# Small products of a batch divided over the two column halves of TensorE's array, and moved

**Trace summary.** How to read it: one execution, slowest core, us unless ns; L and a number is a source line. 1 busy time by engine, 2 the same in 40 slices (tenths; PEclk the granted TensorE clock), 3 DMA queues, 4 the chain that set the end, 5 groups by cost and what they waited for, 6 DMA issues and landing times.

```text
span 369.4 us, 7950 instructions
## 1 busy us (share of the span) xinstructions
PE 347.6 (94%) x2690; PEld 167.6 (45%) x2690; DVE 270.9 (73%) x583; ACT 199.8 (54%) x404; POOL 132.8 (36%) x201
## 2 busy tenths in 40 slices
PE   3889999999999999999999999799999999999985
PEld 2665335445545545545545655445454333333321
DVE  3221966979989989989999999968735467666662
ACT  0124547547657657567567678665855333445310
POOL 7042120644643643652652653724605600000000
PEclk9999999999999999999999999999989999999999
DMA  6999650910900900900000000000000011110012
GB/s 149 221 218 206 137 108 2 198 32 30 199 3 18 209 1 4 220 3 0 0 2 3 2 0 2 1 2 2 1 3 0 2 30 28 30 28 13 20 30 57
DMA packets 28991, 20.44 MB, mean 55 GB/s; under 512 B 12280, under 2 KB 28832, under 8 KB 28960
## 3 DMA queue, kind: packets, MB, share of 16 engines
q1 hardware_dynamic: 28352, 19.91, 26.9%
q10 hardware_dynamic: 608, 0.12, 0.2%
HBM read 17.93 MB, written 2.10 MB: 54 GB/s over the span
## 4 chain that ended last, share of the span: by engine, by line
PE 82%; DVE 5%; issue 4%; ACT 4%; POOL 2%; DMA 1%; SPq 0%; DVEq 0%; POOLq 0%; ACTq 0%
PE Sp L1417 13%; PE Sp L1564 7%; PE MM L1701 7%; PE PTB L1429 6%; PE PTB L1679 6%; PE MM L1472 6%; PE MM L1346 6%; PE MM L1349 5%; PE MM L1480 3%; PE MM L1323 2%; PE MM L1327 2%; PE Sp L1295 2%; PE PTB L1395 1%; POOL st L481 1%; PE Sp L1721 1%
## 5 line engine op out<-in xcount | busy, mean ns | idle before, releaser
L1417 PE MATMUL Sp<-eT,G 64*64 64x512 f32 x512 | 64.0, 600 | 0.2 <-issue 0.2
L451 POOL TENSOR_SCALAR_AFFINE_SELECT EP<-EP 128x128 f32<-128x128 f32 x64 | 23.0, 360 | 103.9 <-ACT EP L656 103.9
L593 ACT ACTIVATE PT<-PTB 128x512 f32<-128x512 f32 (+3 forms) x88 | 38.7, 484 | 27.2 <-PE PTB L1429 24.6
L950 DVE TENSOR_SCALAR_CACHE_REDUCE EP<-Sp,sr 128x1024 f32<-128x1024 f32 x32 | 40.3, 1279 | 4.9 <-PE Sp L1417 4.8
L950 DVE TENSOR_SCALAR_CACHE_REDUCE SN<-Sp,sr 128x1024 f32<-128x1024 f32 x32 | 39.9, 1277 | 2.6 <-PE Sp L1417 2.6
L1417 PEld LDWEIGHTS Sp<-eT,G 64*64 64x64 f32 x512 | 18.6, 133 | 30.5 <-issue 30.2
L1244 DVE SCALAR_TENSOR_TENSOR EP<-PTB,negc,PTd 128x512 f32<-128x512 f32 x28 | 19.7, 747 | 14.0 <-PE PTB L1679 14.0
L1472 PE MATMUL MM<-PT,e 128*64 128x512 f32 (+3 forms) x168 | 29.9, 491 | 0.0
L960 DVE SCALAR_TENSOR_TENSOR SN<-SN,EP 128x384 f32<-128x384 f32 (+7 forms) x32 | 27.4, 855 | 3.4 <-POOL EP L451 2.1
L1564 PE MATMUL Sp<-E2T,W1f 64*64 64x512 f32 x224 | 29.8, 628 | 0.0
L960 DVE SCALAR_TENSOR_TENSOR EP<-EP 128x128 f32<-128x128 f32 (+7 forms) x32 | 27.3, 853 | 2.1 <-ACT EP L659 1.9
(11 more groups left out here) (342 smaller groups left out, 687.1 us busy)
## 6 DMA issues: line engine op xcount, KB each, us to landing
XW<-in_x_dram SPq DMA_DIRECT2D x6, 1024.0 KB, 10.3
X<-in_x_dram SPq DMA_DIRECT2D x6, 1024.0 KB, 9.6
out_dram<-xc SPq DMA_DIRECT2D x8, 256.0 KB, 2.6
XW<-in_x_dram SPq DMA_DIRECT2D x2, 576.0 KB, 7.5
X<-in_x_dram SPq DMA_DIRECT2D x2, 576.0 KB, 14.6
XW<-in_x_dram SPq DMA_DIRECT2D x2, 448.0 KB, 11.2
X<-in_x_dram SPq DMA_DIRECT2D x2, 448.0 KB, 14.0
EP<-in_L_tok_W_dram SPq DMA_DIRECT2D x2, 144.0 KB, 3.5
```

Of the source, the lines that this page charges most:

```text
L451: pool.affine_select(out=blk_, in_=blk_, compare_op=ALU.is_ge, fill=0.0, base=0, pattern=[[-1, 128]], channel_multiplier=1).then_inc(tri_d ...
L593: return act.activation(dst, src, ACT.Copy)
L950: dve.tensor_scalar(W4[p % 4], Sp[p % 2][:, :], -SCALE, sr[q][:, place(t), 0:1], ALU.mult, ALU.min, accum_out=negm[q][:, t:t + 1]).then_in ...
L1417: ins = pe.matmul(Sp[p % 2][64 * s:64 * s + 64, CH * c:CH * c + CH], G[q][rows, 128 * t + 64 * s:128 * t + 64 * s + 64], eT[q][rows, :], **ON)
```

**Timings so far.**

- median of 3 runs: 370.95 us (369.96 to 372.1)
- profiled execution: span: 369.4 us
- profiled execution: mean granted TensorE clock: 0.995
- TensorE busy (PE): 347.6 us, 94%
- weight loads (PEld): 167.6 us, 45%
- VectorE busy (DVE): 270.9 us, 73%
- ScalarE busy (ACT): 199.8 us, 54%
- GpSimd busy (POOL): 132.8 us, 36%
- TensorE's share of the chain that ended last: 82%

**Reference program.**

```python
h = tok(x, L0_tok_W)                       # (8, 1024, 64)
h = concat([cls_tok, h], axis=1)
E = layernorm(h)
Q, K, V = E @ WQ.T, E @ WK.T, E @ WV.T
W = Q @ K.T / 8
M = where(W == 0, 0, tril)
x_exp = exp(W - max(W)) * M
A = x_exp / (sum(x_exp) + 1e-9)
h = h + A @ V
feat = mean(layernorm(h), axis=0)          # over the batch
w = softmax(feat @ Wr + br)
h = h + experts(layernorm(h), w)
```

**Patch.** Each value product and each product of the class numbers, which had all 128 columns of the array as weights, becomes two products of 64 columns each (`by_halves`), as do the logits at the end. In the loop the value product of the second four tiles goes behind the transposes of the next batch's tokens and so ahead of the embedding pieces; that of the first four tiles goes behind the last embedding piece, ahead of the next batch's first scores; the class numbers go behind `p_turn(b, 5)`, ahead of the weighted sum, and into another bank. ScalarE's and VectorE's orders follow.

```diff
--- before.py
+++ after.py
@@ -748,17 +748,16 @@
                 g_copies(b + 1, 1 - q)
                 ln2_sq(b - 1)
                 pt_copy(b, 4)
-                sr_copy(b + 1, 1 - q, M1[:, 0:2 * NT])
                 expo(b, q, 6)
                 pt_copy(b, 5)
+                sr_copy(b + 1, 1 - q, Sp[0][:, 0:2 * NT])
                 expo(b, q, 7)
                 if not y_next:
                     h1_wide(1)
 
+                u_copy(b, 0)
                 if y_next:
                     z_copy(b + 2)
-                u_copy(b, 0)
-                if y_next:
                     h_copy(b + 2)
                 pt_copy(b, 6)
                 expo(b + 1, 1 - q, 0, not y_next)
@@ -1078,10 +1077,13 @@
                 mask(b, q, 7)
 
                 ln1_sr(b + 1, 1 - q)
+                if y_next:
+                    o_norm(b, 0)
                 smax(b + 1, 1 - q, 0, not y_next)
                 ln2_e(b - 1)
                 smax(b + 1, 1 - q, 1, not y_next)
-                o_norm(b, 0)
+                if not y_next:
+                    o_norm(b, 0)
                 mask(b + 1, 1 - q, 0, not y_next)
                 if y_next:
                     ln1_centre(b + 2)
@@ -1396,10 +1398,17 @@
                 ins.then_inc(g_ready, 1)
 
             def sr_early(b, q):
-                pe.wait_ge(ot_done, at(2 * (b - 1)))
+                pe.wait_ge(negm_done, at(8 * (b - 1) + 7))
                 for i in range(QG):
-                    ins = pe.matmul(M1[:, 4 * i:4 * i + 4], eT[q][:, 128 * i:128 * i + 128], agT[:, :], **ON)
+                    ins = by_halves(Sp[0], 4 * i, eT[q][:, 128 * i:128 * i + 128], agT[:, :])
                 ins.then_inc(sr_ready, 1)
+
+            def by_halves(bank, col, tokens, rhs):
+
+                for h in range(2):
+                    half = slice(64 * h, 64 * h + 64)
+                    ins = pe.matmul(bank[half, col:col + rhs.shape[1]], tokens[:, half], rhs, **ON)
+                return ins
 
             def keep_up(bank, n):
 
@@ -1456,8 +1465,6 @@
                 if paired:
                     pe.wait_ge(pt_done, at(NCH * b + (NCH if g else QG)))
                     pe.wait_ge(ot_done, at(2 * b + g))
-                    if g == 0:
-                        pe.wait_ge(sr_done, at(b + 2))
                 elif lo == 0:
                     pe.wait_ge(pt_done, at(NCH * b + (NCH if g else QG)))
                     pe.wait_ge(ot_done, at(2 * b + g))
@@ -1477,7 +1484,7 @@
             def o_group(b, g):
                 pe.wait_ge(u_done, at(3 * b + g + 2))
                 for i in range(QG):
-                    ins = pe.matmul(M1[:, D * i:D * i + D], U2[g][:, 128 * i:128 * i + 128], WVT[:, :], **ON)
+                    ins = by_halves(M1, D * i, U2[g][:, 128 * i:128 * i + 128], WVT[:, :])
                 ins.then_inc(o_ready, 1)
 
             def e2_turn(b, bank, paired=False, e2=e232):
@@ -1607,8 +1614,8 @@
                     pe.wait_ge(h1_done, 2)
                 p_turn(b, 2, paired=True)
                 p_turn(b, 3, paired=True)
+                e_turn_early(b + 1, 1 - q)
                 o_group(b - 1, 1)
-                e_turn_early(b + 1, 1 - q)
                 if not y_next:
                     pe.wait_ge(pt_done, NCH * b + 4)
                     keep_up(PTp[0], 256)
@@ -1620,16 +1627,17 @@
                 score(b, q, 6)
                 score(b, q, 7)
                 p_turn(b, 4, paired=True)
+                p_turn(b, 5, paired=True)
                 sr_early(b + 1, 1 - q)
-                p_turn(b, 5, paired=True)
+                u_group(b, q, 0, paired=True)
                 if y_next:
                     y_piece(b + 2, q, 6)
-                u_group(b, q, 0, paired=True)
-                if y_next:
                     y_piece(b + 2, q, 7)
+                    o_group(b, 0)
                 else:
                     layer1(1, NCH * b + 8)
 
+                pe.wait_ge(sr_done, at(b + 2))
                 score(b + 1, 1 - q, 0, not y_next)
                 score(b + 1, 1 - q, 1, not y_next)
                 if y_next:
@@ -1637,7 +1645,8 @@
                 else:
                     pe.wait_ge(h1_done, 4)
                 p_turn(b, 6, paired=True)
-                o_group(b, 0)
+                if not y_next:
+                    o_group(b, 0)
                 p_turn(b, 7, paired=True)
                 if not y_next:
                     pe.wait_ge(dve_steps, nth("bn_bo", 2))
@@ -1756,7 +1765,7 @@
             p_turn(b, 5, paired=True, down=True)
             pe.wait_ge(u_done, 3 * b + 1)
             for i in range(QG):
-                ins = pe.matmul(M1[:, D * i:D * i + D], UT[:, 128 * i:128 * i + 128], WVT[:, :], **ON)
+                ins = by_halves(M1, D * i, UT[:, 128 * i:128 * i + 128], WVT[:, :])
             ins.then_inc(o_ready, 1)
             pe.wait_ge(negm_done, 8 * NB - 1)
             layer1(4)
@@ -1772,10 +1781,10 @@
             layer1(5)
             pe.wait_ge(act_steps, nth("t_uac", 1))
             for i in range(1, QG):
-                ins = pe.matmul(M0[:, D * i:D * i + D], U2[0][:, 128 * i:128 * i + 128], WVT[:, :], **ON)
+                ins = by_halves(M0, D * i, U2[0][:, 128 * i:128 * i + 128], WVT[:, :])
             ins.then_inc(pe_steps, 1)
             pe.wait_ge(act_steps, nth("t_ubc", 1))
-            pe.matmul(PTp[1][:, 0:D], U2[0][:, 0:128], WVT[:, :], **ON).then_inc(pe_steps, 1)
+            by_halves(PTp[1], 0, U2[0][:, 0:128], WVT[:, :]).then_inc(pe_steps, 1)
             def x_turn(x, bank, first, last):
                 for i in range(first, last):
                     ins = pe.transpose(bank[:, 128 * i:128 * i + 128], x[:, 2 * i:2 * i + 2, :], ident[:, :])
@@ -1800,12 +1809,13 @@
             e2_turn(b - 1, M0)
             layer1(8)
             pe.wait_ge(facc_done, NB)
+            by_halves(PTp[0], 64, f64[:, :], WrB[0:64, 0:NEXP])
             for i in range(QG):
-                pe.matmul(PTp[0][:, 16 * i:16 * i + 16], facc[:, 0, 128 * i:128 * i + 128], WrB[:, :], **ON)
-            pe.matmul(PTp[0][:, 64:72], f64[:, :], WrB[0:64, 0:NEXP], **ON).then_inc(pe_steps, 1)
+                ins = by_halves(PTp[0], 16 * i, facc[:, 0, 128 * i:128 * i + 128], WrB[:, :])
+            ins.then_inc(pe_steps, 1)
             pe.wait_ge(act_steps, nth("q_x7c", 2))
             for i in range(QG):
-                ins = pe.matmul(M1[:, 16 * i:16 * i + 16], XT[:, 128 * i:128 * i + 128], WrB[:, :], **ON)
+                ins = by_halves(M1, 16 * i, XT[:, 128 * i:128 * i + 128], WrB[:, :])
             ins.then_inc(pe_steps, 1)
             layer1(9)
             pe.wait_ge(pool_steps, nth("bn_w2", 1))
```

**After the run.** The edit cost 0.53% of the run time.

| | before | after |
|---|---|---|
| median | 370.96 us, 20 runs | 371.88 us, 20 runs |
| ratio | | 1.0053, 95% interval 1.0033 to 1.0072 |
| profiled execution: span | 369.4 us | 369.7 us |
| mean granted TensorE clock of that execution | 0.995 | 0.998 |

The changed kernel is slower by about half a per cent. The ratio is taken over the fast executions alone and stands for some 2 us, while the two medians lie 0.92 us apart. In the profiled executions the difference is what remains of larger parts: the five loop batches lost 4.5 us, and the ends of the program gave back most of it.

What follows compares the result with a forecast made beforehand. TensorE was taken to bound the batch loop, about 28 us a batch; savings of 1.2 less waits of 1.0 leave 0.2 us a batch, 1 us over five batches: 370.95 - 1.0 = 369.9 us, range 366.5 to 375.0.

Steps and rivals of the forecast that it cites:

- The halves load at the same time: In the loop's three small products: both 64-column halves load weights together, so a group costs about 0.45 us.
- the halves had loaded in turn: Opposite case for the small products: 0.90 us a group, nothing saved, 375 us in all; chance of slower 0.28.
- 1.2 us saved from three groups: Per batch, two value products and the class numbers, from 0.84 or 0.79 us each to about 0.45.
- what the move of the first value product costs: Ahead of the next scores, the moved product was charged only a 0.7 us wait for the copy of U.
- The class numbers' wait: With the class numbers moved, TensorE waits some 0.3 us while ScalarE empties the first turned bank.
- The wait for the copy of U: Ahead of the next scores, the first value product starts at about 174.7; TensorE, there at 173.95, waits 0.7 us.
- The ends: After the loop, the tail's value products and logits may add some tenths of a us to the saving.

**Why the prediction was wrong.**

It forecast 1 us less; the measured ratio of 1.0053 (1.0033 to 1.0072) is about 2 us more. The main cause is the place of the first value product, that of the first four tiles. With it alone put back between `p_turn(b, 6)` and `p_turn(b, 7)`, its halves kept and the ScalarE and VectorE steps that serve it moved with it, the batch fell from 28.91 to 27.94 us, against 27.99 before the change, and the kernel from 371.88 to 367.75 us. Below, turn 4 is `p_turn(b, 4)`, and so on.

- **The halves load at the same time: right, a little too fast.** A group of small products in halves was forecast at 0.45 us. The second value product and the class numbers took 0.51 and 0.49 us from start to start, the first value product 0.61. Products with 64 weight columns in one quarter of the array came every 0.056 us; if the halves had loaded in turn, sixteen times that would be 0.90. The forecast of 1.2 us saved from three groups, 1.1 by its own terms, was 0.9. The Trainium skill says in TensorEngine Tiling (Array Packing), Key Properties: "Different tiles can execute LdWeights and Matmul in parallel"; the 0.51 us agrees. The change of neighbour that the moves buy is small: 0.62 us between products of full width, 0.51 beside the embedding pieces. The Trainium skill says in TensorEngine Tiling (Array Packing), Key Properties, that a change of tiling mode drains the engine; the 0.1 us is in keeping with it, though the wider weight load of the next product lies in the same distance.
- **The step that failed: what the move of the first value product costs.** The sum credited its halving in full, 0.84 to 0.45 us, and charged its move with nothing but a wait for the copy of U. The product had stood between turns 6 and 7, and turn 7 cannot start before ScalarE has copied a bank. Taking it out shortened that stretch from 1.61 to 1.43 us, 0.18 us and not 0.84; a wait of 0.51 us appeared there, which the prediction did not list. In its new place it cost 0.61 us. So 0.43 us were lost where 0.39 were to be gained. With it back the stretch took 1.48 us, 0.05 more than empty.
- **The class numbers' wait: right mechanism, too small.** They too covered a copy. Forecast were 0.3 us of wait; the idle time was 0.58 us, and turn 4 to turn 5 went only from 1.42 to 1.35 us. Turn 5 started 0.65 us behind the start of ScalarE's copy (171.05 against 170.40), where the forecast had allowed about 0.4.
- **The wait for the copy of U: start right, wait smaller.** The product was to start 6.0 us after turn 4 and started 5.95 us after it, when ScalarE was done. TensorE waited 0.19 us and not 0.7, since it had lost time before. With the class numbers put back between turns 4 and 5 the wait was 0.59 us and the batch 0.07 us shorter: ScalarE's row of exponentials and copies, whose first exponential had itself waited 0.17 us for VectorE, sets this start, and some 0.5 us less work on TensorE ahead of it moved it by no more than 0.07 us.
- **The ends: more than some tenths, and in part luck.** When the last loop batch was over, the profiled execution after stood 3.2 us behind that of before (209.84 against 206.67), at the first product of layer 2 only 0.3 (275.45 against 275.12). The two kinds of logits took 0.48 and 0.56 us in place of 0.99 each, the value products were shorter, and 1.2 us lie in a stretch where the clock of before was lower, which is not the logits' doing: with whole logits at full clock that stretch took 3.45 us, and 3.44 in the changed kernel. Without these 1.2 us and the 0.95 us that the execution after was ahead before any changed instruction ran, the 0.3 us between the two profiled executions would be 2.5.

The loop thus lost 0.92 us in the batch shown and 4.5 us in five, where 1.0 was to be gained: a miss of 5.5 us. That the measured time still lies within the forecast's range, 2 us from its centre, is luck. The halves without any move took 366.12 us, ratio 0.992 (0.9876 to 0.9963); the moves without halves 380.15 us, ratio 1.0317 (1.0253 to 1.038). The halves saved, and the moves cost more than that. The two other moves did not pay either: with the first value product back in its place the batch took 27.94 us, with all three in their old places 27.76.

**What to carry to other kernels.**

A product that stands in a wait costs little there, and its duration is not what removing it saves: read the start-to-start distance of its neighbours, and ask what the second of them waits for. Before a product is moved ahead of something on the path, follow its own input back through the engine that makes it. A shorter form of an operation and a new place for it are two changes, and here the first alone was worth more than both.

**What the runs showed of the hardware.**

Two column halves load weights side by side: sixteen instructions of 64 weight columns took 0.51 us, and eight of 128 columns 0.84 us, with 64 columns streamed; with 4 it was 0.49 and 0.82 us.

The granted clock dropped in the profiled execution of the kernel before while TensorE worked; in that after it dropped only in the last 2 us, behind TensorE's last product. The same stretch at the end, 268 to 276 us, of the kernel before (busy time by engine, then the granted clock):

```profile
268.00:276.00 8.00, 7.84 (x66) 4.78 (x66) 3.08 (x15) 4.26 (x6) 0.29 (x1) 0.79 0.01 3
```

and of the kernel after:

```profile
268.00:276.00 8.00, 7.44 (x103) 4.05 (x102) 4.76 (x20) 6.19 (x9) 2.86 (x5) 1.00 0.01 3
```

One microsecond at a time, the clock of before was 0.50 (the lower of its two levels, 1.2 GHz) from 271 to 274 us, behind the whole logits and a wait of 0.39 us. From the logits' end to the first product of layer 2 it was 4.66 us before (270.46 to 275.12) and 3.44 after (272.01 to 275.45). With the moves alone, also with whole logits, the clock stayed at 1.00 there and the same stretch took 3.45 us (280.93 to 284.38), so the 1.2 us are the clock's, and the logits' form alone does not bring the drop.

Nor does the drop keep to that place: with the halves alone the clock was 0.50 from 36 to 40 us, with the moves alone 0.69 from 248 to 252. And the kernel before does not always have one. Of its 25 executions timed beside the experiments, seven had a mean clock of 1.000 and took 368.0 to 369.1 us; the others, at 0.979 to 0.995, took 369.9 to 374.2. Of the changed kernel's twenty, twelve had 0.997 to 0.999 and took 370.7 to 372.4 us; the others, at 0.989 to 0.994, took 372.5 to 374.9. By the medians of the two groups with the higher clock, 368.3 and 371.3 us, the change costs an estimated 3 us, more than the ratio of all shows. What brings the drop is not shown.
